# Row maxima in strips of 256 keys for two query tiles at a time, in an attention kernel

## The diff under test

The rounds of groups 1 to 15 take two query tiles and 512 keys (256 in each half of the array's rows) with four matmuls, where they took one query tile and 1,024 keys with two. Thirteen rounds go over all keys for query tiles 0 and 1, thirteen more for tiles 2 and 3; the thirteenth of each has 132 keys in each half. A partial maximum is kept for each of 13 strips, where there were 7 pieces. The seven key chunks of the next head are made five in its first group and two in its second, where there were three and four. The wait for key chunks is on ScalarE's copy of the high part, where it was on VectorE's low part. The biases of the gates are summed two blocks earlier. Group 0 keeps its form.

```diff
--- before.py
+++ after.py
@@ -40,6 +40,8 @@
 N_BLOCKS = GROUPS_OF_QUERIES * BLOCKS
 PIECE = 512
 PIECES = 7
+STRIP = 256
+STRIPS = BLOCKS
 REST = (TILES // 2) * P + LAST - (PIECES - 1) * PIECE
 PAIRS = 2 * BLOCKS
 CHUNKS = -(-HALF_TILES // 4)
@@ -55,7 +57,7 @@
 OT_AT = 2
 Y_AT = 3
 QP_AT = 5
-K_AT = [[7, 9, 11], [1, 4, 6, 8]]
+K_AT = [[4, 6, 8, 9, 11], [1, 4]]
 MAX_ROWS_AT = BLOCKS - 1
 ROWS_AT, RESIDUAL_AT = Y_AT + 1, Y_AT + 2
 ROOT_AT, NORM_AT, TURNED_AT, KEPT_AT, LOW_AT = range(RESIDUAL_AT + 3, BLOCKS)
@@ -107,6 +109,12 @@
         return r // QT, [r % QT]
     n = r - (PIECES - 1) * QT
     return PIECES - 1, [2 * n, 2 * n + 1]
+
+
+def strip_of(r):
+
+    n, j = r // STRIPS, r % STRIPS
+    return n, j, STRIP if j < STRIPS - 1 else REST
 
 
 def use(what, n):
@@ -192,7 +200,7 @@
         o_norm = sb("o_norm", [P, QT, DH], F32)
         oT = sb("oT", [P, QG], BF16)
         yT = sb("yT", [P, NQ], F32)
-        part_max = sb("part_max", [P, QT, PIECES], F32)
+        part_max = sb("part_max", [P, QT, STRIPS], F32)
         neg_max = sb("neg_max", [P, QT], BF16)
         rden = sb("rden", [P, QT], F32)
         ident = sb("ident", [P, P], F32)
@@ -586,15 +594,28 @@
                     pe.wait_ge(wo_lo, 1)
                 k_products(h, c, bank).then_inc(bank_ready, 1)
 
+            def strip_products(g, r):
+
+                h, half = g // HALVES, g % HALVES
+                n, j, width = strip_of(r)
+                for i in range(2):
+                    q = half * QG + (2 * n + i) * P
+                    for a in range(2):
+                        rows = slice(a * DH, (a + 1) * DH)
+                        m = pe.matmul(mx[:, a, i * STRIP:i * STRIP + width], q_hi[rows, h % 2, q:q + P],
+                                      K[rows, h % 2, 0, j * STRIP:j * STRIP + width], start=i == 0, stop=True,
+                                      skip_group_check=True)
+                return m
+
             def max_pair(g, r):
                 h, half = g // HALVES, g % HALVES
                 if g > 1 or r > 0:
                     pe.wait_ge(mx_taken, (g - 1) * PAIRS + r)
                 if r == 0 and h > 0:
                     pe.wait_ge(bank_free, USE["QP", h, half] + 1)
-                if h > 0 and (len(queries_of(r)[1]) > 1 or r % QT == 0):
-                    pe.wait_ge(bank_free, USE["K", h, queries_of(r)[0]] + 1)
-                max_products(g, r, mx).then_inc(mx_ready, 1)
+                if h > 0 and half == 0 and r < STRIPS and r % 2 == 0:
+                    pe.wait_ge(bank_hi, HIGH["K", h, r // 2])
+                strip_products(g, r).then_inc(mx_ready, 1)
 
             def first_max_pair(r):
                 b = turn("M", r)
@@ -1327,7 +1348,10 @@
                 if r == 0:
                     dve.wait_ge(max_step, g)
                 dve.wait_ge(mx_ready, (g - 1) * PAIRS + r + 1)
-                max_of(g, r, mx).then_inc(mx_taken, 1)
+                n, j, width = strip_of(r)
+                dve.tensor_reduce(part_max[:, 2 * n:2 * n + 2, j],
+                                  mx[:, :, :].rearrange("p a (n k) -> p n a k", n=2)[:, :, :, 0:width], AX.XY,
+                                  ALU.max).then_inc(mx_taken, 1)
 
             def minus_max(g):
                 if g > 0:
@@ -1336,7 +1360,7 @@
                     for r in (PAIRS - 2, PAIRS - 1):
                         at, value = use("M", r)
                         dve.wait_ge(ring_free[at], value)
-                dve.tensor_reduce(neg_max[:, :], part_max[:, :, :], AX.X, ALU.max, negate=True).then_inc(max_step, 1)
+                dve.tensor_reduce(neg_max[:, :], part_max[:, :, 0:STRIPS if g > 0 else PIECES], AX.X, ALU.max, negate=True).then_inc(max_step, 1)
 
             minus_max(0)
 
@@ -1378,7 +1402,7 @@
                     heads_low(g - 1)
                 elif b == OT_AT + 1:
                     gates_low()
-                if b == QP_AT and g == 0:
+                if b == Y_AT and g == 0:
                     gate_biases()
                 if b == Y_AT + 1 and g > 0:
                     add_output(g - 1)
```

## The program it belongs to

```python
x = x + attention(layernorm(x), ctx_768)          # q = x Wq, k = ctx Wk, v = ctx Wv
sim = einsum('bihd,bjhd->bhij', q, k) * 64 ** -0.5
out = einsum('bhij,bjhd->bihd', softmax(sim), v) @ Wo + bo
...
x = x + gated_cell(layernorm(x), wf, uf, bf, wi, ui, bi, wc, uc, bc, wo, uo, bo, in_c)
```

## Baseline

| | |
|---|---|
| median of three runs | 918.54 us (915.63 to 919.12) |
| the profiled execution | 918.74 us |
| its span in the trace | 916.9 us |
| TensorE matmul busy | 885.3 us, 97% |
| GpSimd busy | 829.5 us, 90% |
| ScalarE busy | 708.2 us, 77% |
| VectorE busy | 601.3 us, 66% |
| chain that ended last | TensorE 71%, GpSimd 19%, VectorE 6%, ScalarE 3% |
| mean granted TensorE clock | 0.987 of full speed |

### Profiler output for the unedited kernel

How to read it: one execution, slowest core, us unless ns; L and a number is a source line. 1 busy time by engine, 2 the same in 40 slices (tenths; PEclk the granted TensorE clock), 3 DMA queues, 4 the chain that set the end, 5 groups by cost and what they waited for, 6 DMA issues and landing times.

```text
span 916.9 us, 31495 instructions
## 1 busy us (share of the span) xinstructions
PE 885.3 (97%) x14429; PEld 537.1 (59%) x14429; DVE 601.3 (66%) x647; ACT 708.2 (77%) x804; POOL 829.5 (90%) x470
## 2 busy tenths in 40 slices
PE   6998999999999999999999999999999999999987
PEld 4333665656666566666566665666566665666554
DVE  3876767676676667676666667676766667675414
ACT  4987878787787778787787878787887878787874
POOL 6698998999899998999999988999899988999993
PEclk7999999999999999999999999999999999999998
DMA  8000000000000000000000000000000000000000
GB/s 210 1 1 2 2 2 2 3 2 3 3 3 2 3 2 3 2 3 3 3 2 2 2 3 3 3 2 3 2 2 2 3 3 2 25 3 3 2 1 24
DMA packets 8028, 7.86 MB, mean 9 GB/s; under 512 B 1432, under 2 KB 6808, under 8 KB 7896
## 3 DMA queue, kind: packets, MB, share of 16 engines
q1 hardware_dynamic: 7464, 4.67, 2.0%
q10 hardware_dynamic: 432, 1.18, 0.4%
HBM read 5.33 MB, written 0.52 MB: 6 GB/s over the span
## 4 chain that ended last, share of the span: by engine, by line
PE 71%; POOL 19%; DVE 6%; ACT 3%; issue 1%; DMA 1%; DVEq 0%; POOLq 0%
PE sc L716 21%; POOL prob_lo L478 16%; PE accs L750 10%; PE mx L565 9%; PE accs L752 8%; PE accs L755 8%; PE sc L736 4%; DVE part_max L1255 4%; PE accs L549 2%; POOL V L431 1%; ACT prob L1052 1%; PE accs L551 1%; PE accs L553 1%; DVE o_norm L1357 1%; ACT V L985 1%
## 5 line engine op out<-in xcount | busy, mean ns | idle before, releaser
L478 POOL TENSOR_TENSOR prob_lo<-prob 128x1024 bf16<-128x1024 f32 (+1 forms) x416 | 762.8, 1863 | 55.7 <-ACT prob L1052 53.3
L1255 DVE TENSOR_REDUCE part_max<-mx 128x1 f32<-128x1024 f32 x368 | 450.1, 1223 | 223.6 <-PE mx L565 223.1
L1052 ACT ACTIVATE prob<-sc 128x1024 f32<-128x1024 f32 (+1 forms) x416 | 396.9, 1006 | 140.2 <-PE sc L736 140.0
L750 PE MATMUL accs<-V,prob 128*128 128x65 bf16 x3264 | 306.3, 193 | 9.1 <-POOL prob_lo L478 7.0
L752 PE MATMUL accs<-V,prob 128*128 128x64 bf16 x3264 | 304.4, 194 | 0.0
L750 PEld LDWEIGHTS accs<-V,prob 128*128 128x128 bf16 x3264 | 228.4, 98 | 64.3 <-issue 33.6
L716 PE MATMUL sc<-q_hi,K 64*128 64x512 bf16 (+1 forms) x1664 | 245.9, 374 | 0.0
L752 PEld LDWEIGHTS accs<-V,prob 128*128 128x128 bf16 x3264 | 232.4, 97 | 0.2
L755 PE MATMUL accs<-V,prob_lo 128*128 128x65 bf16 x3264 | 231.5, 193 | 0.0
L1070 ACT CAST sc<-shift 128x1024 f32<-128x1024 bf16 x192 | 188.4, 981 | 6.1
L716 PE MATMUL sc<-q_lo,K 64*128 64x512 bf16 (+1 forms) x832 | 156.9, 374 | 0.0
(11 more groups left out here) (243 smaller groups left out, 520.1 us busy)
## 6 DMA issues: line engine op xcount, KB each, us to landing
V<-in_ctx_dram ACTq DMA_DIRECT2D x3, 384.0 KB, 6.2
V<-in_ctx_dram SPq DMA_DIRECT2D x3, 384.0 KB, 8.2
V<-in_x_dram SPq DMA_DIRECT2D x2, 256.0 KB, 7.3
K<-in_L_xattn_Wo_dram SPq DMA_DIRECT2D x2, 256.0 KB, 9.6
ctx_lo<-in_x_dram SPq DMA_DIRECT2D x1, 512.0 KB, 4.2
V<-in_L_xattn_Wq_dram SPq DMA_DIRECT2D x1, 256.0 KB, 7.5
out_dram<-xnT_lo SPq DMA_DIRECT2D x1, 256.0 KB, 2.3
out_dram<-V SPq DMA_DIRECT2D x2, 128.0 KB, 1.9
```

The lines of the kernel that those rows point to most:

```text
L478: pool.tensor_tensor(prob_lo[:, s, :], prob[:, s, :], prob_hi[:, s, :], ALU.subtract).then_inc(lo_pool, 1)
L750: pe.matmul(acc4[:, qt, :], hi, V[:, off:off + DH + 1], start=t == 0 and qt == 0, stop=False, skip_group_check=True)
L1052: act.activation(p, sc[step % 2][:, :, 0:score_columns(step)], ACT.Exp, scale=SCALE).then_inc(p_ready, 1)
L1255: return dve.tensor_reduce(part_max[:, qts[0], piece:piece + 1], b[:, :, :], AX.XY, ALU.max)
```

## Expected

The prediction took TensorE, streaming nearly without a break with GpSimd close behind, to set the end. Weight loads (0 to 2 us) and GpSimd's pace (0 to 4 us, partly given back) summed to +0 to +3 us: 919.5 us, between 912 and 928.

## Timing with the edit

The kernel now needs 0.63% more time.

| | before | after |
|---|---|---|
| median | 917.58 us (914.82 to 919.22, 8 runs) | 923.37 us (920.85 to 924.47, 8 runs) |
| ratio | | 1.0063, 95% interval 1.0047 to 1.0078 |
| span in the trace | 916.9 us | 922.6 us |
| TensorE matmul busy | 885.3 us | 886.7 us |
| GpSimd busy | 829.5 us | 829.9 us |

The kernel is slower by 5.8 us. TensorE's matmuls, VectorE, ScalarE and GpSimd are busy within 3 us of what they were. Only TensorE's weight loads grew, from 537.1 to 560.9 us, and they overlap its matmuls. The change from GpSimd to VectorE and TensorE in the chain is a hint that a wait for VectorE grew.

The account below looks back on a forecast made before the run.

Parts of the forecast that it names:

- within 0.5%: Whole kernel: measured time within 0.5% of the kernel before, given a chance of 0.50.
- a case that had a chance of 0.28: Whole kernel: slower than the kernel before by over 0.5%, chance 0.28.
- The work of a round stays, and two more weight loads cost 0 to 2 us: TensorE rounds: still 1,024 columns; extra weight loads 0 to 5 ns a round, 0 to 2 us over 15 groups.
- The new waits on key chunks end early: Waits on keys: the new ones end early, as the old ones did; no cost was given.
- The group with three chunks took as long as the one with four, so moving chunks is nearly free: Key chunks in neighbouring groups: moving them keeps their number, and groups with three and four took equally long.
- Five and two chunks cost 0 to 4 us through GpSimd's pace: Blocks without a chunk: GpSimd's 3.73 us paces them, 0.1 us for some six blocks in eight groups, partly given back.
- The sum of +0 to +3 us: Whole kernel: the costs of weight loads and GpSimd's pace together, +0 to +3 us, mostly hidden in the noise.
- The way to a faster kernel that the forecast named: TensorE's second rounds: earlier reduces gain 30 ns in each of 195 blocks, ending at 912 us; faster by over 0.5%: 0.22.

## Looking back

### Why the prediction was right in its parts and missed the likeliest case

The kernel was forecast at 919.5 us, between 912 and 928, with "within 0.5%" as the likeliest case; it took 923.37 us, slower by 5.8 us or 0.63%, a case that had a chance of 0.28. The range held it, the likeliest case did not. The loss is made of four small things, of which the forecast had two. The shares are read from the traces, as the distance from block 2 of group 0 to the last round, which took 756.06 us before and 761.71 us after:

| cause | us in all | how it was shown |
|---|---|---|
| a short round placed as the 13th, a full one in the last block | 1.87 | the changed kernel with the short rounds last: 1.87 less; the same placing in a kernel with wide rounds: 1.86 more |
| the gate biases summed in block 3 of group 0 | 1.71 | block 3 takes 5.50 us, not 3.78; this line alone put into the kernel before: 1.71 more, ratio 1.0022 (1.0010 to 1.0034) |
| chunks five and two, with the row of blocks without one | 1.45 | the kernel before with the new split and the early gate biases takes 1.45 more than with the early gate biases alone |
| narrow matmuls | 0.62 | the changed kernel with the short rounds last, against the kernel before with the new split and the early gate biases |

Together 5.65 us. In the changed kernel, both short rounds put last, the gate biases back in block 5 and the last chunk made in block 10 instead of 4, the time is that of the kernel before: ratio 0.9997 (0.9986 to 1.0008). So the main cause of the slowdown isn't the new shape of a round, which costs 0.6 us, but where the other work was put together with it, which costs 5.0 us. One addition of 128 by 3 numbers makes 1.7 us of that by itself.

- **The work of a round stays, and two more weight loads cost 0 to 2 us.** Right: 0.6 us, and the full reduce kept its 1.23 us.
- **The new waits on key chunks end early.** Right: in the trace after, no round waits for ScalarE's copy of a chunk.
- **The group with three chunks took as long as the one with four, so moving chunks is nearly free.** This was read from two windows that had been cut at equal lengths of 51.20 us. From first round to first round the group with three took 50.76 us and that with four 51.67. So the rows were no evidence for it. By the blocks the move is not free, but costs only 0.21 us a pair of groups.
- **Five and two chunks cost 0 to 4 us through GpSimd's pace.** Right in mechanism and size: 1.45 us. The forecast spread it over six blocks; it stands in the last two, where the lag of GpSimd (two steps of 1.87 us for a block in which TensorE needs 3.63) has grown to a wait. In the last block of the second group that wait of TensorE's matmuls is 0.27 us before and 0.42 us with the new split. Nothing was given back in the fuller groups: each of their two added chunks costs the usual 0.77 us.
- **The sum of +0 to +3 us.** This step failed, because it left out two things that the diff moves. First, the short round: the forecast took all rounds as equal in place. A short round is worth little in an ordinary block (0.10 us, which is what its own matmuls are shorter, as TensorE has scores to do until the reduce is over) and much in the last block of the first group, where scores are shorter than a full reduce (0.41 us). The timeline of before had both distances, 1.74 and 1.32 us between the rounds of a block.
- Second, the gate biases: a line that moves by two blocks was not priced. Before, its addition ended at 99.47 with the GpSimd operation that was running, 0.37 us after it began, in a block that took its usual 4.29 us. In block 3 it began 0.34 us into a GpSimd operation and waited out the rest, 1.56 us, with the reduce for TensorE's next round behind it.

The Trainium skill, SBUF — State Buffer, section "Who interferes with whom", says that a VectorE instruction with two SBUF inputs contends with a GpSimd instruction that reads SBUF, as its second input comes through the read interface that the two share, and that this sharing works as an exclusive lock. This case's traces agree: the addition lasts 1.56 or 0.37 us according to when it starts within a GpSimd operation, and ended within 0.05 us of that operation's end in the traces of all eight kernels. The subtraction shortly before it, with one input in PSUM, took 0.68 us and overlaps another GpSimd operation.

The way to a faster kernel that the forecast named, that shorter matmuls let the reduce start earlier and TensorE's wait for it before the second round shrinks, isn't there. The reduce of a full round starts 0.44 us after the round's first matmul (437.95 to 438.39) with strips and 0.43 us (437.36 to 437.79) with wide matmuls. And in an ordinary block of the kernel before, TensorE's matmuls did not wait: the first reduce ended at 418.47, and the second round began at 418.54, 0.21 us after the scores before it.

What stays open: why an execution has one low-clock stretch more or less than another, told below. It moves single times by some 2 us, so the shares above are read from blocks at full clock. The kernel with only the split and the early gate biases lost 5.0 us by its ratio and 3.2 us by its blocks; against executions of the kernel before at the same mean granted clock it lost 2.8 us.

### What to carry to other kernels

Where one engine is busy 97% of the time, as TensorE here, moving work of equal size can still have a price: look at what the moved piece was hiding behind in its old place, and at what hides it in the new one. The shortest stretch of filler between two dependent rounds is the place for the smallest round, and a stretch that another engine paces is the place for extra work. To compare stretches of a trace, cut them where the work begins, not at equal lengths. A tiny VectorE operation with two SBUF operands should stand where nothing waits for the operation behind it, if GpSimd is busy nearly all the time.

### What the runs showed of the hardware

Four matmuls of 256 columns, with four weight loads, held TensorE within a few ns as long as two of 512, in two halves of the rows: 0.07 to 0.09 us more for the 48 full rounds of two groups, 0.62 us more for all 360.

A VectorE addition of 128 by 3 numbers with both inputs in SBUF took 0.37 or 1.56 us, and ended with the GpSimd operation during which it began.

An execution may have a short stretch at the lower of TensorE's two clock levels, 1.2 and not 2.4 GHz, near the start. In the profile of before the first block of group 0 ran for the most part at it, with a mean granted clock of 0.55 of full speed; with the gate biases moved alone, the same stretch ran at full clock. TensorE had done the same ahead of both: an idle 2.49 us, then four small matmuls, as the first line shows for before (for the others, the windows' columns as above; the clock is the third number from the end):

```profile
76.13 0.38 PE L572 MATMUL accs<-identb,neg_max 128*128 128x128 bf16 x4 [2.49 <-DVE neg_max L1339]
```

```profile
76.44:79.96 3.52, 3.52 (x20) 1.26 (x20) 1.22 (x1) 1.61 (x2) 1.46 (x2) 0.55 0.02 7
```

```profile
75.65:77.60 1.95, 1.95 (x20) 0.88 (x20) 1.22 (x1) 1.24 (x2) 1.11 (x1) 1.00 0.06 13
```

The stretch takes 3.52 us at the lower clock and 1.95 at the full one, so one such stretch makes 1.6 us, nearly as much as the largest cause above. The span of that experiment's profile, 916.2 us, is no longer than that of before although its block 3 lost 1.72 us: its block 0 is 1.69 us shorter, and its first round comes 0.8 us earlier. A single execution doesn't show a difference of this size, while the blocks and the repeated runs do.
